# A decoder layer on one core: the row maxima of scores spread over more units, and the first tile's heads finished in one go

## The chip, the cores and the metric

The kernel runs on one core of a Trainium2 chip. The metric is the device time of one execution in microseconds. The three runs of the kernel before lie within 0.4 us of each other.

## The reference

One decoder layer, normalised after each block, on x of 4 x 256 tokens with 128 features. What it computes, cut to what matters:

```python
Q, K, V = heads(x @ Wq.T), heads(x @ Wk.T), heads(x @ Wv.T)          # 16 heads of 8
rel_idx = clip(pos[None, :] - pos[:, None], -32, 32) + 32
scores = (einsum('bihd,bjhd->bhij', Q, K) + einsum('bihd,ijd->bhij', Q, rel_k[rel_idx])) / sqrt(8)
attn = softmax(scores)
ctx = einsum('bhij,bjhd->bihd', attn, V) + einsum('bhij,ijd->bihd', attn, rel_v[rel_idx])
x = layernorm(x + ctx @ Wo.T + b_o)
q, k, v = x @ xWq.T + bq, ctx_1024 @ xWk.T + bk, ctx_1024 @ xWv.T + bv
x = layernorm(x + softmax(where(mask == 0, -1e9, q @ k.T / sqrt(128))) @ v @ xWo.T + bo)
h = silu(x @ w1.T * s1) * (x @ w2.T * s2)                            # 512 hidden
h = gelu(h @ h1.T * t1); h = gelu(h @ h2.T * t2)
x = layernorm(x + h @ w3.T * s3)
```

## The kernel before

The 256 query positions are two tiles (f = 0, 1) of 128. Self-attention goes in 32 **units**: unit q is tile q // 16, a batch and a group of four heads. Each engine has one hand-written list of instructions, and the lists meet through semaphores. An engine works its list strictly in the order written, so an instruction that waits holds up all that stand behind it.

A unit passes through the engines in two parts. The first part finds the row maxima, which serve as the shift of the softmax. TensorE makes the natural scores (`natural`, L606, two pairs into banks 0 and 1) and the distance scores (L615, bank 2). VectorE takes maxima from them (`maxima`, L1377 and L1380) and, after each fourth unit, two small steps that close the group (L1387, L1389). TensorE turns the result (`turn_shift`, L586), ScalarE copies it (`copy_shift`, L983), POOL cuts it into three parts (`cut_shift`, L1197 to L1200), and SP sends it to DRAM and back into the stacked queries (`place_shift`, L437 and L442). Each placement serves eight units: tile 1's first serves units 16 to 23, its last units 24 to 31.

The second part is the unit itself. POOL flattens its queries (`flatten`, L1219), which for units 0, 8, 16 and 24 must wait for the placement. TensorE makes scores (`scores`, L627), VectorE adds the relative part (`add_relative`, L1405 and L1408), ScalarE takes two exponentials (`probabilities`, L992 and L996), POOL keeps the border columns (`keep_border`, L1225), and two units later TensorE makes values (`values`, L647). After each four units the value sums are copied (`copy_values`, L1002), turned (`turn_values`, L659) and copied out by VectorE (`keep_values`, L1415); the list `TURN_BANK` says which bank takes the turned sums. If it is bank 7, which the value sums fill too, the next unit's values wait for VectorE's copy.

The loop over q in range(32) stands once in each engine's list. Before the loop, maxima of the first 18 units (`AHEAD`) are taken; in the loop, unit q's step brings the maxima of unit q + 18. Relative steps of tile 1 (`relative`, L574, numbered 10 to 19) stand behind units named in `REL_BEHIND`; `place_shift` of tile 1 waits for all of them, `rel_ready`. Scores, relative steps and some others take turns in two pairs of banks, in the order of the list `PAIRS`; each waits for the one two places before it (`pair_free`).

Tile 0's attention ends inside the loop: the relative values (`relative_values`, L689) at units 16 and 17; on VectorE two transposes (`turn_relative`, L1426), a reciprocal, four steps that add shifted parts (`add_shifts`, L1438) and a division (`divide_heads`, L1444); then heads turned (`turn_heads`, L698), attention out (L707), moments and norm (L1463 to L1487, with POOL's L1234 and L1235), x turned (L718), cross queries and cross scores (L723, L731), mask and maxima (L1501, L1504), exponentials (L1034), turned probabilities (L741), cross values (L753). Tile 1 follows behind the loop, between the matmuls of the network (L771, L786, L798, L810).

## Time and profile before

| | |
|---|---|
| median of 3 runs | 221.12 us (220.9 to 221.28) |
| profiled execution | 221.7 us, its span 219.9 us |
| granted TensorE clock, mean | 0.962 |
| busy: TensorE, VectorE, ScalarE, POOL | 191.6, 155.7, 124.2, 102.5 us |
| largest groups | network matmuls L786; VectorE's maxima L1377, 64 of 680 ns |

Times in the profile count from the span's start; the profiled execution's own time holds 1.8 us around the span. The busy shares are means over stages that are bound by different engines, so the stage between 51.7 us (the first unit's add) and 141.3 us (the network's first matmul) has to be read by itself. In a timeline row the first number is the start, the second the time from there to the end of the instructions merged in the row, and what stands in brackets is the engine's idle time ahead of it with the instruction that ended it.

### The profile page before, as it was taken

The numbers are of one execution on the slowest core, as the hardware profiler recorded it, in microseconds if no ns is written. First come the engines' busy times: TensorE is split into PE (matmuls) and PEld (weight loads), VectorE is DVE, ScalarE is ACT, GpSimd is POOL, SyncE is SP. The second block draws the span as 40 slices with busy tenths as digits, with TensorE's granted clock in tenths as the row PEclk, the third lists the DMA queues.
The fourth block names the chain that finished last, engine by engine and source line by source line (L and its number), as shares of the span: only waits on it lengthen the run. The fifth ranks groups of instructions, "written<-read, shape, count | busy, mean of one in ns | idle before, by whom it ended". The sixth has DMA issues, their size and how long they took to land.

```text
span 219.9 us, 4818 instructions
## 1 busy us (share of the span) xinstructions
PE 191.6 (87%) x1882; PEld 142.5 (65%) x1882; DVE 155.7 (71%) x351; ACT 124.2 (56%) x198; POOL 102.5 (47%) x156
## 2 busy tenths in 40 slices
PE   7995598999788896799675989999999999999990
PEld 4652367776577774567553657578867878787890
DVE  6798698999999999417969585789564355662024
ACT  4810028728777885645754796596536854654210
POOL 9207451449656879833996816350881030030003
PEclk9997559999999999999999999999999999999997
DMA  5376999563000000004140004110000000010001
GB/s 162 109 199 172 240 285 289 99 185 115 19 3 1 12 3 9 11 14 168 44 173 3 1 15 182 24 72 3 0 0 0 1 3 0 0 48 3 0 0 48
DMA packets 14438, 14.93 MB, mean 68 GB/s; under 512 B 1872, under 2 KB 11344, under 8 KB 14416
## 3 DMA queue, kind: packets, MB, share of 16 engines
q1 hardware_dynamic: 12928, 12.92, 19.7%
q10 hardware_dynamic: 1488, 1.71, 3.2%
q8 instruction: 15, 0.25, 0.5%
q14 instruction: 7, 0.06, 0.1%
HBM read 12.33 MB, written 2.29 MB: 66 GB/s over the span
## 4 chain that ended last, share of the span: by engine, by line
PE 53%; DVE 24%; ACT 7%; DMA 6%; issue 4%; SPq 3%; POOL 1%; ACTq 1%; POOLq 0%; DVEq 0%
PE ps L786 17%; DVE mq L1377 7%; PE ps L689 5%; PE ps L771 5%; PE ps L647 4%; DVE R L1408 4%; PE ps L627 4%; PE ps L606 4%; PE ps L574 2%; DMA k_st<-k_way 2%; DVE ps L1405 2%; DMA k_way<-k_part 2%; ACT R L976 2%; ACT poth L992 2%; PE ps L810 2%
## 5 line engine op out<-in xcount | busy, mean ns | idle before, releaser
L1377 DVE TENSOR_REDUCE mq<-ps 128x2 f32<-128x512 f32 x64 | 40.9, 680 | 3.6 <-PE ps L606 3.6
L786 PE MATMUL ps<-hid,h_upper 128*128 128x512 f32 x128 | 41.0, 401 | 1.1 <-issue 0.5
L606 PE MATMUL ps<-k_st,q_st 128*128 128x256 bf16 x128 | 24.1, 305 | 6.1 <-DMA k_st<-k_way 4.5
L786 PEld LDWEIGHTS ps<-hid,h_upper 128*128 128x128 f32 x128 | 23.4, 188 | 7.3 <-DVE hid L1538 1.0
L627 PE MATMUL ps<-flat,k_st 128*128 128x128 bf16 x256 | 19.6, 219 | 6.8 <-ACT poth L992 6.2
L786 PE MATMUL ps<-hid,h_lower 128*128 128x512 f32 x64 | 25.0, 391 | 0.0
L1234 POOL TENSOR_SCALAR rstd<-mv 128x2 f32<-128x2 f32 x12 | 3.1, 261 | 46.0 <-DVE mv L1481 45.6
L1219 POOL COPY flat<-q_st 128x512 bf16<-128x512 bf16 x32 | 22.0, 690 | 3.2 <-PE ps L539 3.2
L627 PEld LDWEIGHTS ps<-flat,k_st 128*128 128x128 bf16 x256 | 15.1, 97 | 11.7 <-issue 10.2
L992 ACT ACTIVATE poth<-ps 128x512 f32<-128x512 f32 x32 | 18.9, 591 | 6.1 <-DVE ps L1405 6.0
L1408 DVE TENSOR_TENSOR R<-ps,R 128x512 f32<-128x512 f32 x32 | 21.8, 681 | 0.0
L606 PEld LDWEIGHTS ps<-k_st,q_st 128*128 128x128 bf16 x128 | 11.9, 118 | 13.4 <-DVE mq L1377 6.3
L996 ACT ACTIVATE R<-R 128x512 f32<-128x512 f32 x32 | 20.1, 629 | 0.0
L1225 POOL COPY Rx<-poth 128x128 f32<-128x128 f32 x32 | 10.2, 319 | 19.7 <-ACT poth L992 19.4
L976 ACT ACTIVATE R<-ps 128x1024 f32<-128x1024 f32 x16 | 15.9, 1024 | 5.4 <-PE ps L574 5.2
L1405 DVE TENSOR_TENSOR ps<-ps,Rx 128x128 f32<-128x128 f32 x32 | 9.3, 289 | 9.7 <-PE ps L627 9.6
L647 PE MATMUL ps<-R,vw 128*32 128x128 f32 x256 | 13.6, 284 | 1.0 <-ACT pvc L1002 1.0
L1197 POOL CAST mt<-nmT 16x256 bf16<-16x256 f32 x8 | 6.1, 757 | 17.5 <-ACT nmT L983 17.5
L983 ACT ACTIVATE nmT<-ps 16x256 f32<-16x256 f32 x8 | 3.0, 369 | 19.4 <-PE ps L586 19.4
L786 PEld LDWEIGHTS ps<-hid,h_lower 128*128 128x128 f32 x64 | 12.0, 188 | 2.6
L1380 DVE TENSOR_REDUCE mr<-ps 128x4 f32<-128x264 f32 x32 | 13.4, 420 | 0.0
L574 PE MATMUL ps<-q_st,table 128*128 128x128 bf16 x160 | 12.5, 222 | 0.8 <-ACT R L976 0.6
(152 smaller groups left out, 419.0 us busy)
## 6 DMA issues: line engine op xcount, KB each, us to landing
h_whole<-in_h SPq DMA_DIRECT2D x2, 1024.0 KB, 5.3
k_st<-k_way SPq DMA_DIRECT2D x12, 128.0 KB, 4.6
q_way<-q_part SPq DMA_DIRECT2D x4, 192.0 KB, 3.8
k_way<-k_part SPq DMA_DIRECT2D x4, 192.0 KB, 2.8
k_st<-k_way ACTq DMA_DIRECT2D x6, 128.0 KB, 4.4
q_st<-q_way SPq DMA_DIRECT2D x6, 128.0 KB, 4.5
slide<-in_relv SPq DMA_DIRECT2D x1, 768.0 KB, 7.4
xT_sb<-in_xT SPq DMA_DIRECT2D x2, 256.0 KB, 3.1
```

The lines of the kernel that those rows point to most:

```text
L574: last = mm(ps[:, bank + e // 4, e % 4 * P:(e % 4 + 1) * P], table[:, at:at + P], q_st[:, f, :, :, k, :].rearrange("p h e b -> p e h b"), ...
L606: last = mm(ps[:, n % 2, e * S:(e + 1) * S], positions(f, b, h), keys(b, h), start=True, stop=True)
L627: last = mm(ps[:, at, k * P:(k + 1) * P], keys(b, h)[:, jh * P:(jh + 1) * P], queries(q, k), start=True, stop=True)
L647: last = mm(ps[32 * k:32 * k + 32, 7, q % G * P:(q % G + 1) * P], vw[:, at:at + 32], p, start=(side == 0), stop=(side == 1))
L786: last = mm(ps[:, BANKS[f][o], :], h_part[layer][m][:, c:c + P], hid[f][:, layer, a, k, :], start=(k == 0 and n == 0), stop=(k == NO - 1 a ...
L976: run(to, ps[:, bank:bank + 2, :].rearrange("p n (k e m) -> p m e (n k)", k=4, e=2), ACT.Copy).then_inc(rel_copied, 1)
L992: run(poth[:, q % POTH].rearrange("p k i -> p (k i)"), ps[:, bank_of("unit", q) + 1, :], ACT.Exp, scale=float(DK) ** -0.5).then_inc(exp_ot ...
L996: run(tile, tile, ACT.Exp, scale=float(DK) ** -0.5).then_inc(exp_near, 1)
L1219: gp.tensor_copy(flat[:, q % FLAT], q_st[:, f, K4 * g:K4 * g + K4, :, :, b]).then_inc(flat_done, 1)
L1377: v.tensor_reduce(mq[:, at, h:h + 2], ps[:, n % 2, :].rearrange("p (h j) -> p h j", h=2), AX.X, ALU.max).then_inc(nat_read, 1)
L1405: v.tensor_tensor(there, there, border_tile(f, b, g), ALU.add).then_inc(other_added, 1)
L1408: v.tensor_tensor(tile, ps[:, bank, :].rearrange("p (k i) -> p k i", k=K4), tile, ALU.add).then_inc(near_added, 1)
```

## The change

Four things are done.

- In the loop the maxima of units 18 to 31 no longer stand one behind each of units 0 to 13. `MAX_BEHIND` puts them behind 14 of units 0 to 18, two in every three at first; the relative steps 11 to 19 are put behind other units too.
- Tile 0's two blocks of relative values leave banks 0 and 1, which natural scores now need until unit 18, and take turns in the bank pairs. The second block is split around a natural step.
- VectorE does both transposes behind unit 18, reciprocal and two shifted steps behind unit 19, the other two and the division behind unit 20.
- Each later step of that chain, on every engine, stands two units earlier in the lists; the cross values move into the loop. SP issues the loads of x and of the first mask ahead of the last placement.

The diff, with blank lines and repeated surroundings left out:

```diff
-REL_BEHIND = {0: 11, 1: 12, 3: 13, 4: 14, 5: 15, 7: 16, 8: 17, 9: 18, 11: 19}
+REL_BEHIND = {1: 11, 2: 12, 4: 13, 5: 14, 7: 15, 8: 16, 10: 17, 11: 18, 14: 19}
+MAX_BEHIND = {0: 18, 1: 19, 3: 20, 4: 21, 6: 22, 7: 23, 9: 24, 10: 25, 12: 26, 13: 27, 15: 28, 16: 29, 17: 30, 18: 31}
+PE_RV = (16, 17)
@@ PAIRS
         PAIRS.append(("rel", REL_BEHIND[at]))
+    if at in PE_RV:
+        PAIRS.append(("rv", PE_RV.index(at)))
-TURN_BANK = (7, 7, 2, 2, 2, 2, 2, 7)
+TURN_BANK = (7, 7, 7, 7, 2, 2, 2, 7)
 def bank_of(what, n):
-    if what == "rv" and n < 2:
-        return 0
@@ SP
             place_shift(0, 1)
-            for half in range(2):
-                place_shift(1, half)
+            place_shift(1, 0)
             sp.wait_ge(relv_ready, 2)
             for f in range(2):
                 sp.dma_start(xb[:, 0, 4 * f:4 * f + 4, :], x[f]).then_inc(ld_x_nat, 16)
             sp.dma_start(mask_in[0], mask[0]).then_inc(ld_mask[0], 16)
+            place_shift(1, 1)
@@ TensorE
+                elif kind == "rv":
+                    pe.wait_ge(relv_copied, m + 1)
...
-                elif f == 1:
+                else:
                     pair_free("rv", 2 * f + half)
-                elif half == 0:
-                    pe.wait_ge(nat_read, 2 * UNITS)
-                else:
-                    pe.wait_ge(relv_copied, 1)
...
             for q in range(UNITS):
-                if q == 31:
+                if q == 29:
                     turn_probabilities(0, 1)
                 scores(q)
-                if q == 25:
+                if q == 23:
                     attention_out(0)
-                if q == 28:
+                if q == 26:
                     cross_q(0)
-                if q + AHEAD == UNITS:
+                if q == 19:
                     turn_shift(2 * B - 1)
-                if q in (6, 10):
+                if q in (6, 10, 14, 18):
                     turn_values(q // G - 1)
-                if q + AHEAD < UNITS:
-                    natural(q + AHEAD)
+                if q in MAX_BEHIND and q not in PE_RV:
+                    natural(MAX_BEHIND[q])
                 if q >= LAG:
                     values(q - LAG)
                 if q in REL_BEHIND:
                     relative(REL_BEHIND[q])
-                if q in (14, 18, 22, 26):
+                if q in (22, 26):
                     turn_values(q // G - 1)
-                if q in PE_RV:
-                    relative_values(0, PE_RV.index(q))
-                if q == 24:
+                if q == 16:
+                    relative_values(0, 0)
+                    natural(MAX_BEHIND[q])
+                if q == 17:
+                    relative_values(0, 1, (0, 1))
+                    natural(MAX_BEHIND[q])
+                    relative_values(0, 1, (2, 3))
+                if q == 22:
                     turn_heads(0)
-                if q == 27:
+                if q == 25:
                     turn_x(0, 0)
+                if q == 26:
+                    cross_scores(0)
                 if q == 28:
-                    cross_scores(0)
+                    turn_probabilities(0, 0)
                 if q == 30:
-                    turn_probabilities(0, 0)
+                    cross_values(0)
             turn_values(6)
-            cross_values(0)
@@ ScalarE: copy_shift goes with MAX_BEHIND, the last at 19; copy_heads 23 -> 21, copy_x 26 -> 24,
@@          copy_q 27 -> 25, cross_exp and copy_probabilities 29, 30 -> 27, 28
@@ POOL
-                if (q + AHEAD) % G == 0 and q + AHEAD <= UNITS:
-                    cut_shift((q + AHEAD) // G - 1)
+                if q in (3, 9):
+                    cut_shift(MAX_BEHIND[q] // G - 1)
                 keep_border(q)
-                if q + 3 < UNITS:
+                if q == 22:
+                    flatten(q + 2)
+                if q != 21 and q + 3 < UNITS:
                     flatten(q + 3)
+                if q in (15, 19):
+                    cut_shift(6 + (q == 19))
@@          first_residual 19 -> 20, reciprocal_deviation 24 -> 22, second_residual 28 -> 26
@@ VectorE
-                if q in (6, 10):
+                if q in (6, 10, 14, 18):
                     keep_values(q // G - 1)
-                if q in (15, 19, 23, 27):
+                if q in (23, 27):
                     keep_values(q // G - 1)
-                if q + AHEAD < UNITS:
-                    maxima(q + AHEAD)
-                if 18 <= q < 20:
-                    turn_relative(0, q - 18)
+                if q in MAX_BEHIND:
+                    maxima(MAX_BEHIND[q])
+                if q == 18:
+                    turn_relative(0, 0)
+                    turn_relative(0, 1)
+                if q == 19:
+                    sum_reciprocal(0)
+                    add_shifts(0, (0, 1))
                 if q == 20:
-                    sum_reciprocal(0)
-                    add_shifts(0, (0,))
-                if q == 21:
-                    add_shifts(0, (1, 2))
+                    add_shifts(0, (2, 3))
+                    divide_heads(0)
                 if q == 22:
-                    add_shifts(0, (3,))
-                    divide_heads(0)
-                if q == 24:
                     moments(0, 0, 0)
                     moments(0, 0, 1)
@@          normed 25 -> 23, mask_scores 28 -> 26
```

## Rows read from the trace of the kernel before

**Rows 1.** Busy time by stage: start:end, length, each engine's busy us.

```profile
51.70:87.80 36.10, 30.49 (x501) 23.81 (x498) 35.73 (x82) 27.91 (x45) 27.46 (x48) 1.00 0.05 13
87.80:99.80 12.00, 10.40 (x175) 6.56 (x175) 3.80 (x10) 6.40 (x11) 6.42 (x13) 1.00 0.05 12
...
110.80:134.30 23.50, 18.65 (x258) 13.76 (x262) 16.25 (x45) 17.16 (x35) 14.12 (x26) 1.00 0.18 65
...
141.30:219.90 78.60, 72.17 (x358) 58.52 (x358) 40.31 (x98) 40.75 (x62) 20.16 (x24) 0.98 0.04 14
```

**Rows 2.** Timeline of VectorE: the adds of units 3, 4, 13, 14, 18.

```profile
59.10 0.30 DVE L1405 TENSOR_TENSOR ps<-ps,Rx 128x128 f32<-128x128 f32 x1
...
61.47 0.29 DVE L1405 TENSOR_TENSOR ps<-ps,Rx 128x128 f32<-128x128 f32 x1
...
84.72 0.29 DVE L1405 TENSOR_TENSOR ps<-ps,Rx 128x128 f32<-128x128 f32 x1
...
87.79 0.29 DVE L1405 TENSOR_TENSOR ps<-ps,Rx 128x128 f32<-128x128 f32 x1
...
100.23 0.30 DVE L1405 TENSOR_TENSOR ps<-ps,Rx 128x128 f32<-128x128 f32 x1 [3.88 <-PE ps L627]
```

**Rows 3.** Timeline of TensorE: unit 4's step, scores of units 10 and 18.

```profile
60.82 0.61 PE L627 MATMUL ps<-flat,k_st 128*128 128x128 bf16 x8
61.27 0.60 PE L606 MATMUL ps<-k_st,q_st 128*128 128x256 bf16 x4
...
61.93 0.43 PE L647 MATMUL ps<-R,vw 128*32 128x128 f32 x8
...
62.51 0.62 PE L574 MATMUL ps<-q_st,table 128*128 128x128 bf16 x8
...
76.59 0.61 PE L627 MATMUL ps<-flat,k_st 128*128 128x128 bf16 x8 [0.74 <-ACT poth L992]
...
99.80 0.62 PE L627 MATMUL ps<-flat,k_st 128*128 128x128 bf16 x8
```

**Rows 4.** Timeline of ScalarE: exponentials of units 3 and 9, gate weights.

```profile
59.43 0.60 ACT L992 ACTIVATE poth<-ps 128x512 f32<-128x512 f32 x1 [0.65 <-DVE ps L1405]
...
75.86 0.59 ACT L992 ACTIVATE poth<-ps 128x512 f32<-128x512 f32 x1
...
79.61 1.05 ACT L1065 ACTIVATE g_upper<-g_whole 128x1024 fp32r<-128x1024 f32 x1
```

**Rows 5.** Timeline of SP: the issues of the last placement.

```profile
92.04 0.78 SPq L437 DMA_DIRECT2D m_way<-mt  x2
94.15 1.47 SPq L442 DMA_DIRECT2D q_st<-m_way  x2
```

**Rows 6.** Timeline of POOL: a shift cut's first operation, two flattens.

```profile
88.78 0.76 POOL L1197 CAST mt<-nmT 16x256 bf16<-16x256 f32 x1 [0.95 <-ACT nmT L983]
...
103.42 0.66 POOL L1219 COPY flat<-q_st 128x512 bf16<-128x512 bf16 x1
...
107.79 1.20 POOL L1219 COPY flat<-q_st 128x512 bf16<-128x512 bf16 x1
```

**Rows 7.** Timeline of VectorE: tile 0's heads.

```profile
101.06 1.24 DVE L1426 STREAM_TRANSPOSE relt<-relc 128x1024 f32<-128x1024 f32 x1
...
106.95 1.53 DVE L1438 SCALAR_TENSOR_TENSOR catt<-relt,con,catt 128x512 f32<-128x512 f32 x2
...
110.12 0.69 DVE L1444 TENSOR_TENSOR catt<-catt,lsum 128x512 f32<-128x512 f32 x1
```

**Rows 8.** Timeline of ScalarE: behind the cross exponentials, to the loop's last exponential.

```profile
128.72 0.58 ACT L1039 ACTIVATE xn<-ps 128x512 f32<-128x512 f32 x1
...
130.20 0.59 ACT L1039 ACTIVATE xn<-ps 128x512 f32<-128x512 f32 x1
...
133.10 0.65 ACT L996 ACTIVATE R<-R 128x512 f32<-128x512 f32 x1
```

**Rows 9.** Timeline of TensorE: tile 0's first block of relative values.

```profile
93.14 1.94 PE L689 MATMUL ps<-R,slide 128*32 128x256 f32 x32 [1.38 <-ACT R L996]
```

More of the change, by code:

```diff
@@ L114 @@
         PAIRS.append(("rel", REL_BEHIND[at]))
+    if at in PE_RV:
+        PAIRS.append(("rv", PE_RV.index(at)))
 PAIRS += [("rv", 3), ("rv", 2)]
-PE_RV = (16, 17)
-TURN_BANK = (7, 7, 2, 2, 2, 2, 2, 7)
+TURN_BANK = (7, 7, 7, 7, 2, 2, 2, 7)
 EARLY_SHIFTS = (AHEAD - 1) // G
 def bank_of(what, n):
-    if what == "rv" and n < 2:
-        return 0
     return 3 + 2 * (PAIRS.index((what, n)) % 2)
@@ L1084, in _ @@
             for q in range(UNITS):
-                if (q + AHEAD) % G == 0 and q + AHEAD <= UNITS:
-                    copy_shift((q + AHEAD) // G - 1)
+                if q in MAX_BEHIND and MAX_BEHIND[q] % G == 0:
+                    copy_shift(MAX_BEHIND[q] // G - 1)
+                if q == 19:
+                    copy_shift(2 * B - 1)
                 if q > G and q % G == LAG - 1:
                     copy_values(q // G - 1)
-                if q == 23:
+                if q == 21:
                     copy_heads(0)
-                if q == 26:
+                if q == 24:
                     copy_x(0, 0)
+                if q == 25:
+                    copy_q(0)
                 if q == 27:
-                    copy_q(0)
-                if q == 29:
                     cross_exp(0, 0)
@@ L1098, in _ @@
                     copy_probabilities(0, 0)
-                if q == 30:
+                if q == 28:
                     copy_probabilities(0, 1)
@@ L1274, in _ @@
             for q in range(UNITS):
-                if (q + AHEAD) % G == 0 and q + AHEAD <= UNITS:
-                    cut_shift((q + AHEAD) // G - 1)
+                if q in (3, 9):
+                    cut_shift(MAX_BEHIND[q] // G - 1)
                 keep_border(q)
-                if q + 3 < UNITS:
+                if q == 22:
+                    flatten(q + 2)
+                if q != 21 and q + 3 < UNITS:
                     flatten(q + 3)
+                if q in (15, 19):
+                    cut_shift(6 + (q == 19))
                 if q in (11, 12):
@@ L1283, in _ @@
                     centre_slide()
-                if q == 19:
+                if q == 20:
                     first_residual(0)
-                if q == 24:
+                if q == 22:
                     reciprocal_deviation(0, 0, 0)
                     reciprocal_deviation(0, 0, 1)
-                if 21 <= q < 24:
+                if 21 <= q < 25:
                     turn_mask(0, q - 21)
                 if q == 26:
-                    turn_mask(0, 3)
-                if q == 28:
                     second_residual(0)
@@ L1546, in _ @@
                 add_relative(q)
-                if q in (6, 10):
+                if q in (6, 10, 14, 18):
                     keep_values(q // G - 1)
-                if q in (15, 19, 23, 27):
+                if q in (23, 27):
                     keep_values(q // G - 1)
-                if q + AHEAD < UNITS:
-                    maxima(q + AHEAD)
-                if 18 <= q < 20:
-                    turn_relative(0, q - 18)
+                if q in MAX_BEHIND:
[3 more added lines that the diff above has]
+                    turn_relative(0, 1)
+                if q == 19:
+                    sum_reciprocal(0)
+                    add_shifts(0, (0, 1))
                 if q == 20:
-                    sum_reciprocal(0)
-                    add_shifts(0, (0,))
-                if q == 21:
-                    add_shifts(0, (1, 2))
+                    add_shifts(0, (2, 3))
+                    divide_heads(0)
                 if q == 22:
-                    add_shifts(0, (3,))
-                    divide_heads(0)
-                if q == 24:
                     moments(0, 0, 0)
                     moments(0, 0, 1)
-                if q == 25:
+                if q == 23:
                     normed(0, 0, 0)
                     normed(0, 0, 1)
-                if q == 28:
+                if q == 26:
                     mask_scores(0, 0)
```

## The prediction, made before the changed kernel was run

> **What bounds the kernel now.** I read the table of stages first, then the timelines of VectorE, TensorE and ScalarE inside the loop over units, then SP's and POOL's. From 51.7 to 87.8 us (units 0 to 13) VectorE is busy 35.7 of 36.1 us and TensorE 30.5: VectorE binds. From 87.8 to 99.8 us VectorE works 3.8 of 12.0 us, because units 14 to 17 have no maxima beside them and TensorE runs tile 0's two blocks of relative values there [rows 1]. These 8.2 idle microseconds are what the change can use.
>
> VectorE's price of a unit: 2.37 us from one unit's add to the next (59.10 to 61.47) with maxima in it, 3.07 (84.72 to 87.79) when those maxima close a group of four [rows 2]. The add alone is 0.83 (100.23 to the next instruction at 101.06) [rows 2, 7]. So maxima of a unit cost 1.54 and closing a group 0.70. On TensorE scores cost 0.45, the natural scores with their distances 0.66, values 0.58 (starts 60.82, 61.27, 61.93, 62.51) [rows 3].
>
> One loop matters most. Scores alternate between two bank pairs, and a relative step takes a turn in them. So behind a relative step the next scores wait until this unit's exponential has left the same pair. From scores to add 0.43 (99.80 to 100.23), from add to exponential 0.33 (59.10 to 59.43), from exponential to the next scores 0.73 (75.86 to 76.59, a wait that the row itself names) [rows 2 to 4]. That is 1.49 us from one add to the next. Today 2.37 us of VectorE work hide it.
>
> **Step 1, units 0 to 13: four units lose their maxima.** Units 2, 5, 8 and 11 have none now, and each of the four has a relative step behind it. VectorE saves 4 x 1.54 for the maxima and 0.70 for a group that closes later: 6.86. It gives back the uncovered loop, 1.49 - 0.83 = 0.66, four times: 2.6. In two of the four ScalarE has more ahead of the exponential: at unit 5 the copy of the value sums, which waits for values 3; at unit 11 the copy of the gate weights, 1.05 us (79.61) [rows 4], behind a relative copy. I estimate 0.7 and 1.3 for these, and 0.8 for short waits in units 3, 9 and 10, where TensorE waits for a turned shift or for a copy of sums. Given back: 5.4, between 2.6 (the loop alone) and 6.9 (all of it). The add of unit 14 then starts at 87.8 - 6.9 + 5.4 = 86.3 instead of 87.79.
>
> **Step 2, units 14 to 18: a wait becomes a chain.** The turned values of group 2 now go to bank 7, as bank 2 still takes distances. So values 12 must wait until VectorE has copied them out, and that copy stands behind add 14: 86.3 + 0.83 + about 0.25 = 87.4. Queued behind values 12 on TensorE is the last relative step of tile 1, moved from unit 11 to unit 14. SP may place the shifts of units 16 to 23 only after it; before, this was done three units earlier and hidden. Values 0.58 and relative 0.62 [rows 3] bring 88.6. The trace doesn't show the landing of these two transfers. The first pair of a placement, of the same bytes, takes 2.1 us from its first issue (92.04) until SP goes on (94.15); the second pair's issues last 1.47 instead of 0.78 [rows 5], so I take 2.8, between 2.1 and 3.6. At 91.4 POOL flattens unit 16 (0.66 [rows 6]), at 92.1 its scores start, and after scores and values the relative values at 93.1. That is where they start today (93.14 [rows 9]); without the placement TensorE would have been ready for scores 16 at 91.1 (88.6 plus scores 0.45, natural 0.66, a turned shift with its copy about 0.9, values 0.58), 1.0 us sooner. From there to scores 18 it is 6.66 today (99.80 [rows 3]); two natural steps, 29 and 30, are now in it: 6.66 + 1.32. Scores 18 start at 101.1, 1.3 later than before, with unit 31's maxima still to come.
>
> The new bank pair of the relative values costs nothing: unit 18 must wait for unit 17's exponential, and half of the second block covers that. SP issues the x and mask loads before the last placement instead of behind it, at about the same time (they still wait for the relative values), ten microseconds ahead of that placement's transfers: no clash. The weight load queued behind that placement is first read by ScalarE at unit 28, some 15 us later; without that cover ScalarE would stand for its whole landing.
>
> **Step 3, tile 0's heads in one go.** From add 18 to the end of the division VectorE takes 10.58 us today (100.23 to 110.81, the division being 0.69 from 110.12 [rows 2, 7]): five adds, two transposes (1.24), four steps (1.53 for two), the reciprocal, the division. The new order drops two adds (-1.66) and puts in unit 31's maxima with its group (+2.24): 11.2. From add 18 at 101.5 the division ends at 112.7, 1.9 later than before, although two units fewer lie in front of it. Behind it the chain (turned heads, attention out, norm, cross scores, exponentials) passes the same engines in the same order, with units between, so I give it the same length, 17.9 us up to the end of the exponentials at 128.72 [rows 8].
>
> **Step 4, the end of the loop.** From 128.72 ScalarE today has a copy, three units of exponentials, another copy and a copy of weights, up to 133.75 (133.10 + 0.65); a unit costs 1.0 of it (128.72 to 130.20 less a copy of 0.48) [rows 8]. In the new order units 27 to 31 are left at that point, not 29 to 31, and one more copy of weights (1.05) and one of sums (0.5): 2.0 + 1.55 = 3.55 later. This is on the path, as values 28, the cross values and the last relative values all wait for it. Were it all in TensorE's waits, it would cost 0; I take all of it, since those waits are what ScalarE causes. Taking the cross values into the loop changes nothing: the same 16 matmuls stand just behind unit 31 today.
>
> **Step 5, the last shifts.** Add 19 stands behind maxima 31 and both transposes, at 107.1. Its exponential frees POOL's border copy, flatten 22 and then the four operations of the shift cut, 0.76 each (88.78) [rows 6]: 112.2 at the earliest. Two transfer pairs, 2.1 + 2.8, make 117.1, and POOL then flattens 24 and 25 and only after that computes the deviations for the norm. That is about when the norm wants them, so the cover is just used up and each further delay of POOL counts. It will be delayed: beside VectorE's steps on two SBUF operands a flatten took 1.20 instead of 0.66 (107.79 beside the two steps from 106.95) [rows 6, 7]. In one go, four steps and the division meet flatten 22 and the cut: four times 0.54, 2.2. Bounds 0 (all hidden) and 3.6 (each operation waits out a whole step); I take 2.0.
>
> The Trainium skill speaks against the change here: "SBUF — State Buffer", section "Who interferes with whom", says that a VectorE instruction with two SBUF inputs and a GpSimd instruction that reads SBUF exclude each other for the whole instruction. The 1.20 us row agrees with blocking; by the rule the five instructions would cost up to 5 x 0.7 = 3.5 instead of 2.2, and the sum would be 1.5 higher.
>
> **Sum.** Division +1.9, ScalarE's end +3.55, late shifts +2.0: +7.5 at the loop's end. From there to the network and to the end (78.6 us from 141.3 on [rows 1]) nothing is changed. The profiled execution took 221.7 us, its span 219.9; 229.2 by it, and against the median of 221.12 it is 228.5. Differences under 0.2% (0.4 us) can't be told from none.
>
> **Rivals.**
> *It fills the idle time and is faster.* For it: VectorE's 8.2 idle microseconds. If units 2, 5, 8, 11 cost VectorE only their adds, add 14 starts at 80.9, the whole of step 2 moves 5.4 ahead, and the sum is +2.1; with ScalarE's 3.55 in waits it is -1.4, and with the shifts hidden too -3.4: 217.7 us. It decides where add 14 starts before 82 us. Against it: the 0.73 us wait is there in today's trace even under full VectorE load. Chance 0.11. The Trainium skill, "Perfetto Trace Analysis", section "Optimization Strategy", would have this outcome: interleave stages that are bound by different engines.
> *No change*, gains and waits even: 0.05.
> *Slower, but steps 4 and 5 mostly hidden* in the waits that TensorE has in the chain anyway: +1.9 and a part of the rest, 222 to 225.5: 0.25. For it: TensorE idles 4.9 of 23.5 us there today.
> *My forecast*, 226 to 231.5: 0.55.
> *Worse*: POOL and VectorE shut each other out one by one, in step 5 and on VectorE's chain too, above 231.5: 0.04.
>
> So faster 0.11, same 0.05, slower 0.84. The range 222 to 231.5 leaves out the first two and the last (0.20); the forecast's own range is 226 to 231.5.
>
> **What would show it.** Step 1: VectorE idle 0.66 or more after adds 2, 5, 8, 11, add 14 near 86.3. Step 2: TensorE waits for VectorE's copy of sums at unit 14, for flatten at unit 16; scores 18 near 101. Step 3: division ends near 112.7. Step 4: scores 29, not 31, follow the cross exponentials. Step 5: POOL waits for the placed shifts ahead of flatten 24, and cut operations over 1 us. I'm wrong if add 14 comes before 82 us, or if the chain behind the division is shorter than 17.9 us.

## The result, and the profile of the changed kernel

The changed kernel takes 231.66 us (230.42 to 232.11, 4 runs) against 221.2 in the same session: ratio 1.0466, 95% interval 1.0424 to 1.0508. The forecast was 228.5 and its range ended at 231.5: the sign was right, the size was not. The outcome falls, by 0.16 us, under the rival *Worse*, to which the prediction gave 0.04. The profiled execution took 232.11 us, its span 230.3. Line numbers differ by up to ten in this kernel: VectorE's adds are L1415 and L1418, its steps L1448, its division L1454; TensorE's scores are L630.

| place | before | forecast | after |
|---|---|---|---|
| add of unit 14 starts | 87.79 | 86.3 | 85.83 |
| scores 18 start | 99.80 | 101.1 | 101.61 |
| division of tile 0 ends | 110.81 | 112.7 | **116.32** |
| first copy of turned probabilities starts | 128.72 | 130.6 | 135.08 |
| last relative values of the loop start | 134.32 | +5.4, and +2.0 for POOL | 144.79 |
| network starts | 141.26 | +7.5 | 151.71 |

The stages first. Columns as in [rows 1]: start and end, length, busy time of TensorE, its weight loads, VectorE, ScalarE and POOL, then the granted clock, the DMA share and GB/s.

```profile
51.70:85.83 34.13, 28.41 (x464) 21.68 (x462) 29.00 (x67) 26.75 (x43) 24.14 (x43) 1.00 0.04 11
85.83:101.61 15.78, 13.75 (x203) 9.44 (x203) 8.65 (x19) 7.55 (x12) 7.03 (x13) 0.89 0.02 5
101.61:116.32 14.71, 9.30 (x140) 6.69 (x138) 14.04 (x21) 5.32 (x9) 8.15 (x11) 0.88 0.23 76
116.32:135.65 19.33, 15.12 (x182) 11.09 (x182) 12.91 (x36) 11.28 (x26) 12.78 (x21) 0.91 0.17 58
...
151.71:230.30 78.59, 72.17 (x358) 58.58 (x358) 40.36 (x98) 40.79 (x62) 20.21 (x24) 0.98 0.04 14
```

VectorE now idles 5.1 of 34.1 us in the first stage, where it idled 0.4 of 36.1 [rows 1]. The last stage is unchanged (78.6). The granted clock, 1.00 all the way before, is 0.88 to 0.91 in the three stages between.

VectorE's adds of units 3, 6, 9, 12 and 14, which answer to [rows 2]:

```profile
58.38 0.30 DVE L1415 TENSOR_TENSOR ps<-ps,Rx 128x128 f32<-128x128 f32 x1 [0.61 <-PE ps L630]
...
65.58 0.30 DVE L1415 TENSOR_TENSOR ps<-ps,Rx 128x128 f32<-128x128 f32 x1 [1.38 <-PE ps L630]
...
72.39 0.30 DVE L1415 TENSOR_TENSOR ps<-ps,Rx 128x128 f32<-128x128 f32 x1 [0.61 <-PE ps L630]
...
80.72 0.30 DVE L1415 TENSOR_TENSOR ps<-ps,Rx 128x128 f32<-128x128 f32 x1 [1.88 <-PE ps L630]
...
85.83 0.29 DVE L1415 TENSOR_TENSOR ps<-ps,Rx 128x128 f32<-128x128 f32 x1
```

Each of the four stands behind a unit without maxima and waits for scores: 4.48 us in all. TensorE from unit 14 to the end of the loop, against [rows 3, 9]:

```profile
87.08 0.50 PE L650 MATMUL ps<-R,vw 128*32 128x128 f32 x8 [1.58 <-DVE pvs L1425]
...
92.65 0.62 PE L630 MATMUL ps<-flat,k_st 128*128 128x128 bf16 x8 [0.32 <-POOL flat L1226]
...
101.61 0.62 PE L630 MATMUL ps<-flat,k_st 128*128 128x128 bf16 x8
...
111.25 1.01 PE L630 MATMUL ps<-flat,k_st 128*128 128x128 bf16 x8 [1.62 <-ACT poth L997]
...
116.37 0.66 PE L697 MATMUL ps<-con,catt 128*128 128x128 f32 x4 [1.89 <-DVE catt L1454]
...
119.10 2.02 PE L706 MATMUL ps<-w_sb,cattT 128*128 128x128 f32 x8
...
136.28 0.61 PE L630 MATMUL ps<-flat,k_st 128*128 128x128 bf16 x8 [0.62 <-ACT poth L997]
...
137.78 0.61 PE L630 MATMUL ps<-flat,k_st 128*128 128x128 bf16 x8 [0.31 <-ACT poth L997]
139.73 0.43 PE L650 MATMUL ps<-R,vw 128*32 128x128 f32 x8 [1.34 <-ACT pvc L1007]
...
144.79 1.92 PE L688 MATMUL ps<-R,slide 128*32 128x256 f32 x32
```

Values 12 wait for VectorE's copy of sums, scores 16 for a flatten, the turned heads for the division; the scores of unit 22 (at 111.25) took 1.01 us and attention out (at 119.10) 2.02 where the kernel before has 0.61 and 1.11.

VectorE's heads (against [rows 7]) and POOL beside them (against [rows 6]):

```profile
109.24 1.03 DVE L1448 SCALAR_TENSOR_TENSOR catt<-relt,con,catt 128x512 f32<-128x512 f32 x1
...
110.99 2.15 DVE L1448 SCALAR_TENSOR_TENSOR catt<-relt,con,catt 128x512 f32<-128x512 f32 x2
113.24 3.08 DVE L1454 TENSOR_TENSOR catt<-catt,lsum 128x512 f32<-128x512 f32 x1
```

```profile
91.94 0.65 POOL L1226 COPY flat<-q_st 128x512 bf16<-128x512 bf16 x1 [6.32 <-DMA q_st<-m_way]
...
109.67 1.21 POOL L1204 CAST mt<-nmT 16x256 bf16<-16x256 f32 x1
110.95 0.72 POOL L1205 TENSOR_TENSOR nm_rest<-nmT,mt 16x256 f32<-16x256 f32 x1
111.74 1.11 POOL L1206 CAST mt<-nm_rest 16x256 bf16<-16x256 f32 x1
112.93 0.83 POOL L1207 TENSOR_TENSOR mt<-nm_rest,mt 16x256 bf16<-16x256 f32 x1
113.68 0.28 POOL L1232 COPY Rx<-poth 128x128 f32<-128x128 f32 x1
113.91 0.63 POOL L1226 COPY flat<-q_st 128x512 bf16<-128x512 bf16 x1
114.51 1.25 POOL L1248 TENSOR_TENSOR xb<-xb,rows 128x512 f32<-128x512 f32 x1
...
119.98 1.22 POOL L1226 COPY flat<-q_st 128x512 bf16<-128x512 bf16 x2
```

The division took 3.08 us; before it took 0.69. It started at 113.24, ahead of POOL's border, flatten and residual, and ended 0.56 after the residual (114.51 + 1.25 = 115.76). The cut operations took 1.21 and 1.11 where 0.76 is usual. The last row, flattens 24 and 25, names no wait for the last placement, which SP issued here (against [rows 5]):

```profile
113.80 0.79 SPq L439 DMA_DIRECT2D m_way<-mt  x2
115.77 1.47 SPq L444 DMA_DIRECT2D q_st<-m_way  x2
```

ScalarE's copies of turned probabilities, and the loop's last exponential (against [rows 8]):

```profile
135.08 0.57 ACT L1044 ACTIVATE xn<-ps 128x512 f32<-128x512 f32 x1
...
136.56 0.59 ACT L1044 ACTIVATE xn<-ps 128x512 f32<-128x512 f32 x1
...
143.56 0.63 ACT L1001 ACTIVATE R<-R 128x512 f32<-128x512 f32 x1
```

From the first of these starts to the end of the last it is 9.1 us; before 5.0.

### The profile page after: what moved, and what is told of

Read it like the earlier page. It is cut to its first block, busy times and chain, and to the rows that moved or that the text cites. A ratio compares the mean times of both kernels' runs of the same rounds, so it can differ in the third digit from the quotient of the medians.

```text
span 230.3 us, 4820 instructions
## 1 busy us (share of the span) xinstructions
PE 195.4 (85%) x1882; PEld 145.8 (63%) x1882; DVE 159.2 (69%) x351; ACT 124.6 (54%) x198; POOL 102.0 (44%) x156
## 4 chain that ended last, share of the span: by engine, by line
PE 46%; DVE 24%; ACT 9%; issue 7%; DMA 6%; POOL 3%; SPq 2%; ACTq 1%; POOLq 0%; DVEq 0%
PE ps L785 16%; DVE mq L1387 7%; PE ps L688 5%; PE ps L770 4%; PE ps L650 3%; PE ps L609 3%; ACT R L981 3%; DVE R L1418 3%; PE ps L630 2%; DMA k_st<-k_way 2%; PE ps L577 2%; DMA k_way<-k_part 2%; PE ps L752 2%; DVE catt L1448 2%; PE ps L809 2%
## 5 line engine op out<-in xcount | busy, mean ns | idle before, releaser
L630 PE MATMUL ps<-flat,k_st 128*128 128x128 bf16 x256 | 20.8, 227 | 11.0 <-ACT poth L997 9.3
L609 PE MATMUL ps<-k_st,q_st 128*128 128x256 bf16 x128 | 23.6, 302 | 7.0 <-DMA k_st<-k_way 4.3
L630 PEld LDWEIGHTS ps<-flat,k_st 128*128 128x128 bf16 x256 | 15.9, 101 | 16.0 <-issue 13.1
L1226 POOL COPY flat<-q_st 128x512 bf16<-128x512 bf16 x32 | 21.3, 672 | 9.0 <-DMA q_st<-m_way 6.3
L1418 DVE TENSOR_TENSOR R<-ps,R 128x512 f32<-128x512 f32 x32 | 21.8, 682 | 0.1
L1232 POOL COPY Rx<-poth 128x128 f32<-128x128 f32 x32 | 9.4, 294 | 27.1 <-ACT poth L997 26.8
L609 PEld LDWEIGHTS ps<-k_st,q_st 128*128 128x128 bf16 x128 | 12.3, 119 | 14.3 <-DVE mq L1387 5.8
L1415 DVE TENSOR_TENSOR ps<-ps,Rx 128x128 f32<-128x128 f32 x32 | 9.5, 296 | 12.0 <-PE ps L630 11.7
L650 PE MATMUL ps<-R,vw 128*32 128x128 f32 x256 | 14.1, 292 | 3.2 <-DVE pvs L1425 1.6
L650 PE MATMUL ps<-poth,vw 128*32 128x128 f32 x256 | 13.6, 282 | 0.0
```

The costliest lines, as they stand in the source:

```text
L609: last = mm(ps[:, n % 2, e * S:(e + 1) * S], positions(f, b, h), keys(b, h), start=True, stop=True)
L630: last = mm(ps[:, at, k * P:(k + 1) * P], keys(b, h)[:, jh * P:(jh + 1) * P], queries(q, k), start=True, stop=True)
L650: last = mm(ps[32 * k:32 * k + 32, 7, q % G * P:(q % G + 1) * P], vw[:, at:at + 32], p, start=(side == 0), stop=(side == 1))
L1226: gp.tensor_copy(flat[:, q % FLAT], q_st[:, f, K4 * g:K4 * g + K4, :, :, b]).then_inc(flat_done, 1)
L1418: v.tensor_tensor(tile, ps[:, bank, :].rearrange("p (k i) -> p k i", k=K4), tile, ALU.add).then_inc(near_added, 1)
```

## The experiments

Each time is a median beside the kernel before in the same session (220.86 to 221.22 us), with the ratio to it.

**Which half of the change costs.** The maxima go back behind units 0 to 13 and the relative steps to their old units; heads, chain and end stay changed (`no_spread`).

```diff
-REL_BEHIND = {1: 11, 2: 12, 4: 13, 5: 14, 7: 15, 8: 16, 10: 17, 11: 18, 14: 19}
-MAX_BEHIND = {0: 18, 1: 19, 3: 20, 4: 21, ..., 17: 30, 18: 31}
+REL_BEHIND = {0: 11, 1: 12, 3: 13, 4: 14, 5: 15, 7: 16, 8: 17, 9: 18, 11: 19}
+MAX_BEHIND = {q: q + 18 for q in range(14)}
```

Expected: 

> Maxima and relative steps of tile 1 go back behind units 0 to 13 and 0 to 11; banks, heads in one go, the two units forward and SP's order stay. If the spread is what costs (waits in units 2 to 17, two natural steps beside the relative values, unit 31's maxima ahead of the chain): add 14 near 87.8, scores 18 near 99.2, the division ends near 109.5, the time 224 to 225.5. If the chain in one go and the crowded end of the loop cost most, the time stays above 228.

Measured: 224.21 us, 1.0138 [1.0111, 1.0166]. TensorE's clock is 1.00 from 95 us on. Its division and its end of the loop:

```profile
108.09 0.96 DVE L1451 TENSOR_TENSOR catt<-catt,lsum 128x512 f32<-128x512 f32 x1
```

```profile
111.47 1.11 PE L706 MATMUL ps<-w_sb,cattT 128*128 128x128 f32 x8
...
136.25 1.93 PE L688 MATMUL ps<-R,slide 128*32 128x256 f32 x32
```

So with the spread go 7.5 of the 10.5 us. POOL's last shift cut belongs to the spread: it goes back to unit 14, and the division no longer meets it. The other 3 us (2.0 in the profiled execution) come although the division ends 1.8 us earlier than before: from its end (109.05) to the last relative values it is 27.2 us, against 23.5. Of these +3.7 the chain up to the first copy of turned probabilities (126.54) has -0.4 and step 4 +4.1, at full clock, where the forecast had 3.55.

**Where the relative steps stand.** The spread stays; the nine steps stand at units that have maxima (`rel_maxima`).

```diff
-REL_BEHIND = {1: 11, 2: 12, 4: 13, 5: 14, 7: 15, 8: 16, 10: 17, 11: 18, 14: 19}
+REL_BEHIND = {0: 11, 1: 12, 3: 13, 4: 14, 6: 15, 7: 16, 9: 17, 10: 18, 12: 19}
```

Expected: 

> The changed kernel, but the nine relative steps of tile 1 stand at units 0, 1, 3, 4, 6, 7, 9, 10 and 12, which have maxima on VectorE, and no longer at 2, 5, 8 and 11, which have none (nor at 14). Theory (step 1 of the prediction, the loop scores, add, exponential, next scores stands bare where a unit has a relative step and no maxima): VectorE's idle time ahead of adds 3, 6, 9 and 12 (0.61, 1.38, 0.61, 1.88 us, 4.5 together) falls below 1.2 us together, add 14 starts at 82 to 83 instead of 85.83, POOL's wait of 6.32 us for the placement at flatten 16 is gone, scores 18 start at 97 to 98.5 instead of 101.61, and the time is 226 to 227.5 (ratio to the kernel before 1.022 to 1.029). Rival: TensorE's work in units 0 to 13 sets the pace wherever the relative steps stand; then add 14 stays at 85 or later and the time at 230.5 or more. Second rival: the start is earlier, but the chain behind the heads, which waits for units 21 to 26, gives it back; then add 14 is at 83 and the time above 229.5.

Measured: 226.8 us, 1.025 [1.0224, 1.0276]. Idle ahead of adds 3, 6, 9 and 12 is 0, 0.27, 0 and 0.45; 0.37 and 1.43 appear ahead of adds 4 and 10. Together that is 2.5 us, where 4.48 stood. Add 14 starts at 83.18, a little later than expected, and scores 18 at 96.41, sooner. Of the 5.2 us at scores 18, 2.65 lie ahead of add 14 (step 1) and 2.55 between there and scores 18 (step 2). The division met POOL's run as before:

```profile
83.18 0.29 DVE L1415 TENSOR_TENSOR ps<-ps,Rx 128x128 f32<-128x128 f32 x1
...
108.05 3.07 DVE L1454 TENSOR_TENSOR catt<-catt,lsum 128x512 f32<-128x512 f32 x1
```

**POOL against VectorE's steps.** Three runs on the changed kernel: the residual one unit later (`residual_later`); the shift cut ahead of border 19 with the residual at unit 18 (`pool_clear`); the heads in their old portions (`heads_spread`).

```diff
 residual_later, POOL:   -if q == 20: first_residual(0)   +if q == 21: first_residual(0)
 pool_clear, POOL:       +if q == 19: cut_shift(7)         ahead of keep_border(q)
                         -if q == 20: first_residual(0)   +if q == 18: first_residual(0)
 heads_spread, VectorE:  transposes at 18, 19; one step at 20; two at 21; one and division at 22
```

Expected of `residual_later`: 

> POOL's residual of tile 0 (1.25 us) goes behind unit 21's border copy instead of unit 20's, so it no longer runs beside VectorE's division. Theory A (the two engines shut each other out when VectorE reads two SBUF operands and POOL reads SBUF): the division, 3.08 us in the changed kernel, loses 1.2 and takes about 1.9; the kernel comes out 1.2 us faster, near 230.4. Rival B (the division is long for a reason of VectorE's or TensorE's own, such as the lower granted clock there): it stays at 3.08 and the time at 231.7.

Expected of `pool_clear`: 

> POOL's last shift cut goes ahead of unit 19's border copy and the residual behind unit 18's, both into the 4 us in which POOL stands idle before VectorE's steps. Theory A: the steps take 0.75 each and the division 0.7, the division ends near 113.2 instead of 116.3, and the time falls by 3, to 228.5. Rival B: the division keeps its length; the time stays at 231.7. A third possibility, that the chain behind the division takes the 3 us up again: the division ends near 113 and the time stays above 230.5.

Expected of `heads_spread`: 

> Only VectorE's list is changed: transposes behind units 18 and 19, reciprocal and one step behind 20, two behind 21, one and the division behind 22, as before the change; all later steps stay two units earlier. If doing the heads in one go is what costs, add 19 comes 1.2 us earlier, POOL's cut is out of the steps' way, and the time falls by 2 or more, below 229.7. If the cost lies elsewhere (maxima of unit 31 ahead of the chain, the lower clock), the division ends no earlier than 115.5 and the time stays within 1 of 231.7, or rises, since two more adds stand ahead of the division.

Measured: 229.85 us, 1.0406 [1.0356, 1.0455]; 229.78, 1.0391 [1.0353, 1.0428]; 233.45, 1.0567 [1.0536, 1.0599]. The division in the first and the second, and two steps in the third:

```profile
112.66 1.27 DVE L1454 TENSOR_TENSOR catt<-catt,lsum 128x512 f32<-128x512 f32 x1
```

```profile
112.14 0.96 DVE L1456 TENSOR_TENSOR catt<-catt,lsum 128x512 f32<-128x512 f32 x1
```

```profile
110.40 3.75 DVE L1448 SCALAR_TENSOR_TENSOR catt<-relt,con,catt 128x512 f32<-128x512 f32 x2
```

Without the residual in POOL's run the division takes 1.27 us, without the run 0.96. With the heads in old portions POOL's run meets two steps instead, 3.75 us for what takes 1.53 [rows 7]. So the loss follows POOL's run, not the division. `heads_spread` came out as the second case of its expectation, for a reason that the expectation doesn't name. What the wait lasts is not simply the rest of POOL's run: in `residual_later` the division ended at 113.93, ahead of the end of POOL's flatten, which took 1.10 where it took 0.63 in the changed kernel:

```profile
113.33 1.10 POOL L1226 COPY flat<-q_st 128x512 bf16<-128x512 bf16 x1
```

The division ends 2.4 and 3.2 us earlier, the time falls by only 1.8 and 1.9: the granted clock is now 0.51 and 0.50 in 110 to 120 us (first run), and attention out again takes 2.02 us (second run). The rival that the division is long because of the lower clock falls with this: at a lower clock than in the changed kernel it took 1.27 us.

**The end of the loop.** In `no_spread`, ScalarE's two copies of hidden weights move behind the loop, and VectorE's subtractions that read them move back with them (`weights_late`).

```diff
-                if q == 28: copy_hidden_weights(0, 0)
-                if q == 30: copy_hidden_weights(0, 1)
             copy_values(2 * B - 1)
+            copy_hidden_weights(0, 0)
             copy_relative_values(1, 1)
+            copy_hidden_weights(0, 1)
```

Expected: 

> The kernel without the spread (224.21 us measured), and in it ScalarE's two copies of hidden weights (1.05 us each) stand behind the loop, each in a wait for TensorE, and VectorE's two subtractions of these weights behind the first moments of tile 1. Theory (step 4: ScalarE's queue behind the cross exponentials sets the end of the loop): the last relative values start at 134.2 instead of 136.25, and the time is 221.7 to 222.6. Rival: TensorE's own order sets that stretch and the copies lay in its waits; then 223.8 to 224.6.

Measured: 224.46 us, 1.0154 [1.0128, 1.0179]; no gain. TensorE's wait for ScalarE at values 28 falls from 1.34 to 0.40 us, the last relative values start at 135.57 instead of 136.25, the network at 142.89 instead of 143.17; nothing is left of it at the end. My theory fell for these copies: of 2.1 us of ScalarE's work at most 0.9 was on the path. From values 28 (130.50) to the last relative values TensorE's rows name no wait here: its own list fills that stretch.

**Heads in one go, alone.** The kernel before with the new portions of VectorE's heads and nothing else (`one_go`); then with repeated matmuls in TensorE's wait (`one_go_warm`).

```diff
 one_go, VectorE:      both transposes behind 18; reciprocal, two steps behind 19; two steps, division behind 20
 one_go_warm, TensorE: -values(q - LAG)   +values(q - LAG, times=5 if q == 20 else 1)
```

Expected of `one_go`: 

> The kernel before with one edit: VectorE takes both transposes behind unit 18, the reciprocal and two steps behind 19, two steps and the division behind 20. Theory (one go is worth two adds, but the turned heads stand at unit 24 and nothing behind is moved): the division ends 1.5 to 2 us earlier (about 109.2 instead of 110.81), and the time is 220.3 to 221.2, ratio 0.996 to 1.000. Rival: a step taken in one go meets the run of POOL's operations as it did in the changed kernel; then one of the two pairs of steps or the division takes over 2.5 us and the time is 222 or more.

Expected of `one_go_warm`: 

> The kernel before with the heads in one go (225.64 us measured), and TensorE repeats the values of unit 18 four more times at unit 20, into the same places with the same result: about 2 us of matmuls in the wait of 2.74 us for the exponential that stood there. In the run without them the granted clock was 0.87 in 105 to 110 us and 0.50 in 110 to 115, and the scores took 1.01 us instead of 0.61. Theory (the late add left TensorE idle, the clock fell to the lower level, and units 21 to 23 at that clock hold up the turned heads): the clock is 1.00 in 105 to 120, the turned heads start near 113.5 instead of 115.97, and the time is 222.5 to 224. Rival: the clock costs nothing, since the adds behind the division set the pace: 225.2 to 226.2.

Measured: 225.64 us, 1.0203 [1.0167, 1.0238]; 224.46, 1.0167 [1.0125, 1.0208]. TensorE in the first (scores 21, turned heads), then the same two of the second:

```profile
109.14 1.01 PE L627 MATMUL ps<-flat,k_st 128*128 128x128 bf16 x8 [2.74 <-ACT poth L992]
...
115.97 0.66 PE L698 MATMUL ps<-con,catt 128*128 128x128 f32 x4
```

```profile
107.82 0.61 PE L627 MATMUL ps<-flat,k_st 128*128 128x128 bf16 x8 [1.84 <-ACT poth L993]
...
113.47 0.66 PE L699 MATMUL ps<-con,catt 128*128 128x128 f32 x4
```

From scores 18 to the turned heads it is 15.4 us in the first (from 100.55) and 14.3 in the second (from 99.17); before 11.1 (99.80 to 110.87). The division is not earlier either: 10.9 us behind scores 18 in the first, 11.0 before, as steps of 1.63 and a division of 0.95 beside POOL eat the two adds saved. The two adds then stand behind it, and the turned heads, still at unit 24, wait for units 21 to 23. That is 3.2 of the 4.3 us; the lower clock is the other 1.1. The ratios' intervals overlap, so the gain in time is not shown; the clock itself differs plainly, 0.50 against 1.00 in 110 to 115 us. The time of `one_go` came out as its rival has it, but not by the rival's mechanism: no steps and no division took over 2.5 us.

**All mends, and the clock in them.** `mended` is the changed kernel with `pool_clear`, `rel_maxima` and `weights_late` together; `mended_warm` and `after_warm` repeat the values of unit 17 twice and of unit 18 three times more, in `mended` and in the changed kernel.

```diff
 after_warm, mended_warm, TensorE: -values(q - LAG)   +values(q - LAG, times={19: 3, 20: 4}.get(q, 1))
```

Expected of `mended`: 

> The changed kernel with three mends together: POOL's residual at unit 18 and its shift cut ahead of the border of unit 19 (229.78 us measured alone), the relative steps beside maxima, and the two weight copies behind the loop. Theory (the three costs lie one behind the other on the same path, so they add: 1.9, 4 to 5.5 and 2 us off 231.7): 222 to 224, ratio 1.004 to 1.013. Rival: they share a wait, most likely units 21 to 26 on TensorE between the division and the cross exponentials; then 225.5 or more.

Expected of `mended_warm`: 

> The kernel with the three mends (224.12 us measured; granted clock 0.52 and 0.50 in 105 to 115 us), with the same repeats of values as above at units 19 and 20. Theory: the clock stays at 1.00, the turned heads take 0.66 instead of 1.06, attention out 1.1 instead of 2.02, and the time is 221.5 to 223. Rival: the clock falls at a later wait all the same and the time stays at 223.5 to 224.7.

Expected of `after_warm`: 

> The changed kernel, and TensorE repeats the values of unit 17 two more times at unit 19 and those of unit 18 three more times at unit 20, in the waits of 1.10 and 1.62 us that stood there; same result. Theory: the granted clock, 0.66, 0.80 and 0.86 in 110 to 125 us, stays at 1.00 to 115 at least, attention out takes 1.1 us instead of 2.02, and the time falls by 1 to 2 us from 231.7. Rival: the heads wait for VectorE's division, which ends at 116.3 by POOL's run whatever the clock, and only attention out gains: 230.5 to 231.5.

Measured: 224.12 us, 1.0135 [1.0113, 1.0157]; 222.56, 1.0065 [1.0043, 1.0087]; 231.71, 1.0475 [1.0428, 1.0523]. Windows of the first, then of the second:

```profile
105.00:110.00 5.00, 3.82 (x32) 3.00 (x32) 4.85 (x10) 1.71 (x3) 2.44 (x3) 0.52 0.09 23
110.00:115.00 5.00, 3.73 (x33) 3.16 (x32) 0.60 (x2) 2.61 (x5) 2.84 (x5) 0.50 0.25 61
```

```profile
105.00:110.00 5.00, 2.88 (x48) 1.82 (x38) 4.86 (x10) 2.24 (x5) 2.75 (x3) 1.00 0.08 20
110.00:115.00 5.00, 3.32 (x56) 2.59 (x56) 2.82 (x13) 2.15 (x6) 4.03 (x8) 1.00 0.44 152
```

At 1.00 the turned heads take 0.66 us instead of 1.06 and attention out 1.11 instead of 2.02: the lower clock costs 1.6 us there. In the changed kernel the repeats gain nothing: the clock holds to 115 us, behind the wait for the division (2.78 us) and the next (1.26) it is 0.75 in 115 to 120, and the division took 3.07 us.

**The spread alone.** Spread with `rel_maxima`, heads and chain as before. Three places of POOL's last cut and residual: cut ahead of border 19, residual at 18 (`spread_mended`); cut behind flatten 22, residual at 21, masks later (`spread_best`); cut ahead of border 19, residual at 23 (`spread_early`), and that with the values of unit 21 repeated five times (`spread_early_warm`).

```diff
 spread_mended, POOL: +if q == 19: cut_shift(7) ahead of keep_border; first_residual at 18
 spread_best, POOL:    cut_shift(7) behind flatten(22); first_residual at 21; turn_mask at 22 to 25
 spread_early, POOL:  +if q == 19: cut_shift(7) ahead of keep_border; first_residual at 23; turn_mask at 22, 24 to 26
 spread_early_warm, TensorE: +values(q - LAG, times=6 if q == 23 else 1)
```

Expected of `spread_mended`: 

> The spread of the maxima alone, with the relative steps beside units that have maxima (0, 1, 3, 4, 6, 7, 9, 10, 12), POOL's residual at unit 18 and its last shift cut ahead of the border of unit 19; the heads in the steps of the kernel before, and the later steps of that chain at the units of the kernel before. Theory (what the spread costs is the place of the relative steps, and what the rest costs lies in the heads and in the end of the loop): scores 18 start at 96 to 97 instead of 99.80 of the kernel before, the division ends at 109 to 110 instead of 110.81, and the time is 219 to 220.7, ratio 0.990 to 0.998. Rival: the maxima of units 28 to 31 and the last shifts, which now lie beside the relative values and the heads, take it back: 222 or more.

Expected of `spread_best`: 

> The spread with the relative steps beside maxima and the heads and the chain of the kernel before (222.64 us measured with POOL's last cut ahead of border 19 and the residual at unit 18); now the cut stands behind flatten 22, the residual at unit 21 and the masks one unit later. Theory (POOL's run of 5 operations, 4.3 us, stopped TensorE for 2.30 us at unit 21 and cost the clock): that wait falls below 0.8 us, the granted clock is 0.9 or more in 105 to 110 us, the division ends at 108 to 109.3, and the time is 219.5 to 221, ratio 0.993 to 0.9995. Rival: POOL's run meets VectorE's two steps behind unit 21 instead, as it did in the changed kernel; one of them takes over 2 us and the time is 222 or more.

Expected of `spread_early`: 

> The spread with the relative steps beside maxima, heads and chain of the kernel before, POOL's last cut ahead of border 19 (222.64 us measured with the residual at unit 18); the residual now stands at unit 23, behind the division, and the masks at units 22, 24, 25 and 26. Theory (POOL's run is 1.28 us shorter and ends before VectorE's first step): TensorE's wait for flatten 21 falls from 2.30 us to about 1, the granted clock stays above 0.9 in 105 to 110 us, no step of VectorE takes over 1 us, the division ends at 107.5 to 108.7, and the time is 219.5 to 221.2, ratio 0.993 to 1.001. Rival: the steps behind unit 21 meet another POOL operation, or the clock falls all the same, and the time stays at 222 or more.

Expected of `spread_early_warm`: 

> The kernel of the last run (224.08 us measured, granted clock 0.50 in 110 to 120 us), and TensorE repeats the values of unit 21 five more times at unit 23, with the same result: about 2.4 us of matmuls in the wait of 2.83 us for flatten 24. Theory (the wait brings the lower clock, and the clock is what carries the time above that of the kernel before): the clock is 1.00 in 105 to 120 us, attention out takes 1.1 us instead of 2.02 and starts near 113.3 instead of 115.64, and the time is 220.8 to 222.2. Rival: the clock falls all the same, or the pace behind unit 24 is set by the adds and not by TensorE: 223.5 to 224.7.

Measured: 222.64 us, 1.0064 [1.0026, 1.0101]; 226.85, 1.0253 [1.0228, 1.0278]; 224.08, 1.0112 [1.0081, 1.0144]; 223.17, 1.0098 [1.0080, 1.0115]. `spread_best` with such repeats (`spread_best_warm`) took 226.46, 1.0243 [1.0230, 1.0256]: no gain is shown, and of its clock nothing is known. None beats the kernel before; I expected the first three to, and the last to come within 1 us of it. Scores 18 start at about 96 in the first three and the division ends at 109.4, 111.3 and 109.2. Then, in `spread_best`, two steps; in `spread_early`, the scores of unit 24 and attention out:

```profile
105.07 4.01 DVE L1447 SCALAR_TENSOR_TENSOR catt<-relt,con,catt 128x512 f32<-128x512 f32 x2
```

```profile
110.47 1.03 PE L630 MATMUL ps<-flat,k_st 128*128 128x128 bf16 x8 [2.83 <-POOL flat L1225]
...
115.64 2.02 PE L706 MATMUL ps<-w_sb,cattT 128*128 128x128 f32 x8
```

In `spread_mended` TensorE waits 2.30 us for flatten 22 (the expectations call it 21) behind POOL's residual and cut, and the clock is 0.66 in 105 to 110 us. In `spread_early` that wait is still 2.06, not the 1 expected, and TensorE waits 2.83 us for flatten 24, which waits for the last placement, and the clock is 0.50 in 110 to 120; attention out starts 2.4 us later than before, though the division ended 1.6 earlier. With the wait filled the clock is 1.00, and scores 18 to attention out take 17.4 us instead of 19.8. In time the medians differ by 0.9 us, but the ratios' intervals overlap: a gain is not shown.

## Why the forecast missed

The forecast's +7.4 was +10.5. The step that failed is step 3: VectorE's heads cost 3.1 us more than it had. Step by step:

**Step 1 was right.** Idle of 0.61 to 1.88 us stands behind the four units without maxima; add 14 came 0.5 us before its forecast. Moving the relative steps took 2.0 of the 4.5 idle us away and 2.65 off add 14. So their place is a cause; of the 2.5 us left over, 1.8 stand ahead of adds 4 and 10, where none stood.

**Step 2 was right in its waits, 1.0 us short.** Values 12 wait, POOL waits for the placement; from add 14 to scores 18 it was 15.8 us, forecast 14.8. As add 14 came early, scores 18 came only 0.5 us late (101.61). `rel_maxima`, which moves the last relative step from unit 14 to 12, takes 2.55 us off this stretch. What I had not counted: the granted clock is 0.73 in 85 to 90 us, behind the wait of 1.58.

**Step 3 failed: from add 18 to the end of the division, 11.2 us was forecast and 14.3 measured** (102.04 to 116.32). Beside POOL's run one step took 1.03 us for 0.76 (half of 1.53), two took 2.15 for 1.53, the division 3.08 for 0.69: 0.27 + 0.62 + 2.39 = 3.3 us. I had seen the contention and charged it to POOL, whose flatten took 1.20 for 0.66 [rows 6]. The rows that I had chosen from the trace of before show POOL losing to VectorE; VectorE lost little there: its step at 109.19 took 0.82, beside POOL's mask. That VectorE would be held up on its chain I had put into the rival *Worse*, at 0.04. `residual_later`, `pool_clear` and `heads_spread` show the cause. The rule I cited from the Trainium skill, page "SBUF — State Buffer", section "Who interferes with whom", gave up to 3.5 us for five exclusive instructions, and 3.3 were measured, but on VectorE's side. That the two are near is luck, as 2.4 of it fell on one instruction. The same section of the Trainium skill has the earlier issue take the lock; here the division started ahead of three POOL operations and still ended behind all of them.

**Behind the division, 0 was forecast and +0.9 measured** (from the division's end to the first copy of turned probabilities, 18.8 against 17.9). Attention out at the lower clock took 2.02 for 1.11, about the size of this term. In `no_spread`, at full clock, the chain took 17.5.

**Step 4 was 0.5 short in size** (from that copy to the last relative values 9.7 us against 5.6, +4.1, here and in `no_spread`; forecast 3.55) **and right only in part of its cause.** The forecast gave all of it to ScalarE. TensorE's waits for ScalarE in this stretch are 0.62, 0.31 and 1.34; before it has one wait there, the 0.62 of this row:

```profile
129.92 0.61 PE L627 MATMUL ps<-flat,k_st 128*128 128x128 bf16 x8 [0.62 <-DVE R L1408]
```

So 1.65 of the 4.1 us are waits. The other 2.5 are the rest of TensorE's list there, mostly scores and values of two more units, each pair about 1.1 us. That is read from the rows; no run moved these units. `weights_late` agrees: it took 0.9 off the waits and gained no time.

**Step 5 cost 0, not 2.0.** Flattens 24 and 25 did not wait for the placement, since the chain itself was late enough. The mechanism is there: with an earlier division (`spread_early`) it shows as 2.83 us. That this term came to nothing hid 2.0 us of the other misses, by luck.

Sum: division +5.5, chain +0.9, end +4.1, late shifts 0: +10.5, against +10.45 at the network's start.

**The clock was in no step.** In the changed kernel the scores at 111.25 run at the lower of the two levels (a granted clock of 0.50 in 111.2 to 112.3 us: 1.2 of 2.4 GHz) behind waits of 1.10 and 1.62 us. Filling such waits kept 1.00 in three kernels. In `mended` that brought 1.6 us; in the two others the medians fell by 1.2 and 0.9, which the intervals don't tell from none. A wait alone doesn't tell: in `no_spread`, scores behind a wait of 1.63 us took 0.61 us. That an idle TensorE drops to its lower clock is in the Trainium skill, page "TensorE: Matmul & The Clock Gate", section "What's actually happening"; the traces here agree.

**The rival of a faster kernel** needed add 14 before 82 us. Even at 83.18, with step 2's wait for the placement gone, the kernel was slower (1.025): scores 18 started 3.4 us earlier than before, and that was lost behind them. No run came below 82, so the rival's condition itself is untested.

**What stays open:** the last 1.5 us of `mended_warm`. Its division ends 2.1 us earlier than before and its last relative values start 0.65 later (134.97), so it lies in step 4's stretch, which is 8.8 us there against 5.6 before. No run took it apart; its rows, too, name no wait of TensorE from values 28 to those relative values.

## What to carry to other kernels

A unit that loses its cover on one engine must also lose the steps that lengthen its loop: spread the light units and the extra bank turns so that they don't meet. When two engines exclude each other, price the exclusion on the engine that sets the end, against the longest run of the other engine's operations, and move that run, not the victim. And when VectorE's work is bundled, ask what TensorE waits for meanwhile: in `mended`, waits of 1.1 and 1.9 us cost another 1.6 us through the lower clock.

## What I had not expected of the hardware

- A VectorE division of 0.69 us took 3.08 beside operations that POOL issued back to back, to 0.56 us after the last of them. Two steps took 4.01 instead of 1.53.
- The granted clock fell to 0.50 behind TensorE waits of 1.6 to 2.8 us and stayed there up to 10 us (110 to 120 in `spread_early`), in a kernel that runs at 1.00 from 40 to 145 us before the change. Matmuls repeated for nothing in such a wait made `mended` 1.6 us faster.
